# Second and third attention: context in two 128 row blocks that share 64 rows, with the 64 row rests of paired products side by side ahead of a pair of scores

## What was changed

The context now lies in two blocks of 128 channels, 0 to 127 and 64 to 191, which share 64. Two steps form a pair. The first takes a 128 row product from block 0 and its rest of 64 rows from the upper half of block 1; the second takes a 128 row product from block 1 and its rest from the lower half of block 0. The two rests of a pair are then in different halves of the partitions. The 128 row products (`pair_blocks`) stand ahead of the turned probabilities, the rests (`pair_rests`) directly ahead of the next pair of scores. The third chunk of context rows is split by value columns into two halves that form a pair (second attention) or ride in the bank of the whole chunks (third). The last value pair has its rests at the start of the next batch, and the query step moves behind the output projection. ScalarE's copies follow the new order.

The core of the diff:

```diff
+REST = DC - P
+BLOCKS = ((0, P), (REST, DC))
...
-EARLY = ((0, 1, 5), (0, 1, 2), (0, 1, 2), (0, 1, 2))
-GROUPS = (
-    ((2, 6, 8, 3), (4, 9, 10, 7)),
-    ((3, 4), (5, 6), (7,), (8,)),
-    ((3, 4), (5, 6)),
-    ((3, 4),),
-)
-STEPS = tuple(len(e) + sum(len(g) for g in gs) for e, gs in zip(EARLY, GROUPS))
+EARLY = {0: (0, 1, 5), 3: (0, 1, 2)}
+GROUPS = {0: ((2, 6, 8, 3), (4, 9, 10, 7)), 3: ((3, 4),)}
+X_STEP, Q_STEP = 0, 3
+KEY_PAIRS = {1: ((1, 2), (4, 5)), 2: ((1, 2),)}
+VALUE_PAIRS = {1: ((6, 7), (8, 9)), 2: ((4, 5),)}
+STEPS = (11, 10, 6, 5)
...
-KEYS_FIRST = (1, 3, 4, 5, 6, 7, 8, 0, 2)
+KEYS_FIRST = (1, 2, 4, 5, 6, 7, 8, 9, 0, 3)
...
+def late_values(L, t):
+    return () if L == 1 and isinstance(t, int) and t == 0 else VALUE_PAIRS[L][-1]
+def beside_scores(L, p):
+    return (KEY_PAIRS[L] + VALUE_PAIRS[L])[p - 1]
+def copied_by(L, t):
+    return STEPS[L] if L == 1 and isinstance(t, int) and t == 0 else VALUE_PAIRS[L][-1][0]
...
+        def two_blocks(phase, name):
+            src = a[name]
+            w = sb(name, [P, 2, src.shape[-1]])
+            for r, (lo, hi) in enumerate(BLOCKS):
+                loads.append((phase, w[:, r, :], src[lo:hi, :]))
+            return w
...
-        wk = [None] + [resident(2 * L, n, 2, HALF) for L, n in ((1, "L1_Wk"), (2, "L2_WkT"))]
+        wk = [None] + [two_blocks(2 * L, n) for L, n in ((1, "L1_Wk"), (2, "L2_WkT"))]
...
-        wv = [None] + [resident(2 * L, n, 2, HALF) for L, n in ((1, "L1_Wv"), (2, "L2_WvT"), (3, "L3_Wv"))]
+        wv = [None] + [two_blocks(2 * L, n) for L, n in ((1, "L1_Wv"), (2, "L2_WvT"))] + [resident(6, "L3_Wv", 2, HALF)]
...
-        def vv(L, j):
-            n = 512 if L == 1 else 256
-            return V[j][:, 0:CHUNKS[L] * n].rearrange("p (c n) -> p c n", n=n)
+        def values_to(L, j, n):
+            r = n % 2
+            if L == 2:
+                return V[j][:, 384 * r:384 * (r + 1)]
+            if n < 8:
+                return V[j][:, 512 * r:512 * (r + 1)]
+            return V[j][:, 1024 + 256 * r:1024 + 256 * (r + 1)]
+        def values_of(L, j, c, h):
+            if L == 1:
+                at = 512 * c + 64 * h
+            elif c < 2:
+                at = 384 * c + 64 * h
+            else:
+                at = 384 * (h // 2) + 256 + 64 * (h % 2)
+            return V[j][:, at:at + 64]
...
-                        for c in range(2):
-                            sp.dma_start(CT[j][0:CW[c], c, 0:NC],
-                                         src[:, c * HALF:c * HALF + CW[c], :].rearrange("o p n -> p (o n)")
+                        for r, (lo, hi) in enumerate(BLOCKS):
+                            sp.dma_start(CT[j][:, r, 0:NC], src[:, lo:hi, :].rearrange("o p n -> p (o n)")
                                          ).then_inc((s.ctx_in0, s.ctx_in1)[j].sem, 16)
...
                 def prepare(t, j):
                     for n in steps_of(L, t):
-                        step(t, j, n)
+                        if L == 3 or n not in late_values(L, t):
+                            step(t, j, n)
                 def attend(t, j, more):
                     started = not (isinstance(t, int) and t == 0)
                         exp(t, j, 0)
                         if started:
                             v_copy(t - 1, 1 - j)
-                    else:
-                        exp(t, j, 0)
-                        exp(t, j, 1)
-                        if started:
-                            o_copy(t - 1, 1 - j)
-                    for n in EARLY[L]:
-                        if more and not (L == 3 and n == 0):
-                            step(t + 1, 1 - j, n)
-                    if PAIRS[L] == 0:
-                        for h in range(H):
-                            for n in GROUPS[L][h]:
-                                if more:
-                                    step(t + 1, 1 - j, n)
-                            if h + 2 < H:
-                                exp(t, j, h + 2)
-                    for p in range(PAIRS[L]):
-                        if p + 1 < PAIRS[L]:
-                            exp(t, j, 2 * p + 2)
-                            exp(t, j, 2 * p + 3)
-                        for n in GROUPS[L][p]:
+                        for n in EARLY[L][1:] + GROUPS[L][0]:
                             if more:
                                 step(t + 1, 1 - j, n)
+                        return
+                    for n in late_values(L, t):
+                        step(t, j, n)
+                    if more:
+                        step(t + 1, 1 - j, X_STEP)
+                    exp(t, j, 0)
+                    exp(t, j, 1)
+                    if started:
+                        o_copy(t - 1, 1 - j)
+                    for p in range(1, PAIRS[L]):
+                        if more:
+                            for n in beside_scores(L, p):
+                                step(t + 1, 1 - j, n)
+                        exp(t, j, 2 * p)
+                        exp(t, j, 2 * p + 1)
+                        if more and p == 1:
+                            step(t + 1, 1 - j, Q_STEP)
...
+                def part_of(t, j, n, r, rest):
+                    c = 1 - r if rest else r
+                    lo, hi = (REST * c, REST * (c + 1)) if rest else (0, P)
+                    dst = step_bank(L, t, j, n)
+                    if n in sum(KEY_PAIRS[L], ()):
+                        m = sum(KEY_PAIRS[L], ()).index(n)
+                        return ((dst[:, 0:NC], wk[L][lo:hi, c, m * P:(m + 1) * P], CT[j][lo:hi, c, 0:NC]),)
+                    last = CT[j][lo:hi, c, 2 * P:3 * P]
+                    if L == 1 and n >= 8:
+                        return ((dst[:, 0:256], last, wv[1][lo:hi, c, 256 * r:256 * (r + 1)]),)
+                    whole = (dst[:, 0:VN], CT[j][lo:hi, c, r * P:(r + 1) * P], wv[L][lo:hi, c, 0:VN])
+                    if L == 1:
+                        return (whole,)
+                    return (whole, (dst[:, 256:384], last, wv[2][lo:hi, c, P * r:P * (r + 1)]))
+                def pair_blocks(t, j, pair):
+                    for r, n in enumerate(pair):
+                        wait_for(pe, s.copied, STEPS[L] * t + place_of(L, t, n) - 1)
+                        if n == KEY_PAIRS[L][0][0]:
+                            wait_for(pe, (s.ctx_in0, s.ctx_in1)[j], 32 * (t // 2 + 1))
+                        for i, (to, lhs, rhs) in enumerate(part_of(t, j, n, r, False)):
+                            nc.tensor.matmul(to, lhs, rhs, start=(i == 0), stop=False, skip_group_check=True)
+                def pair_rests(t, j, pair):
+                    parts = [part_of(t, j, n, r, True) for r, n in enumerate(pair)]
+                    for i in range(len(parts[0])):
+                        for r in range(2):
+                            to, lhs, rhs = parts[r][i]
+                            ins = nc.tensor.matmul(to, lhs, rhs, start=False, stop=True, skip_group_check=True)
+                            if i == len(parts[0]) - 1:
+                                ins.then_inc(s.proj.sem, 1)
...
+                    elif h == 0 and L == 3:
+                        wait_for(pe, s.copied, STEPS[L] * (t + 1))
                     elif h == 0:
-                        wait_for(pe, s.copied, STEPS[L] * (t + 1))
+                        wait_for(pe, s.copied, STEPS[L] * t + copied_by(L, t))
...
+                    if h == 0 and L in (1, 2):
+                        wait_for(pe, s.copied, STEPS[L] * (t + 1))
                     if h == 0:
...
+                    if L == 2:
+                        step(t, j, X_STEP)
+                    for pair in KEY_PAIRS[L]:
+                        pair_blocks(t, j, pair)
+                        pair_rests(t, j, pair)
+                    if L == 2:
+                        step(t, j, Q_STEP)
+                    for pair in VALUE_PAIRS[L]:
+                        pair_blocks(t, j, pair)
+                        if pair != late_values(L, t):
+                            pair_rests(t, j, pair)
+                    if L == 1:
+                        step(t, j, X_STEP)
+                        step(t, j, Q_STEP)
+                def fourth_attend(t, j, more):
                     started = not (isinstance(t, int) and t == 0)
                     scores(t, j, 0)
-                    if H > 1:
-                        scores(t, j, 1)
                     if started:
                         o_turn(t - 1, 1 - j)
                     for n in EARLY[L]:
                         if more:
                             step(t + 1, 1 - j, n)
-                        if L == 3 and n == 0 and started:
+                        if n == 0 and started:
                             value(t - 1, 1 - j)
-                    if L == 3 and started:
+                    if started:
                         project(t - 1, 1 - j)
-                    if PAIRS[L] == 0:
-                        probs_turn(t, j, 0)
-                        for h in range(H):
-                            if h + 2 < H:
```

(74 more changed lines are left out.)

## The computation

```python
def _L1_xattn_ref(x, context, Wq, Wk, Wv, Wo, bo):        # second: 8 heads of 64
    q = (x @ Wq).reshape(B, S, HEADS, DIM_HEAD).transpose(0, 2, 1, 3)
    k = (context @ Wk).reshape(B, L, HEADS, DIM_HEAD).transpose(0, 2, 1, 3)
    v = (context @ Wv).reshape(B, L, HEADS, DIM_HEAD).transpose(0, 2, 1, 3)
    attn = jax.nn.softmax(jnp.einsum('bhsd,bhld->bhsl', q, k) * scale, axis=-1)
    out = jnp.einsum('bhsl,bhld->bhsd', attn, v)
    return out.transpose(0, 2, 1, 3).reshape(B, S, INNER) @ Wo + bo

# third: the same form with 4 heads of 64 and transposed weights (kp = kv @ Wk.T, vp = kv @ Wv.T)

x = x + jnp.tanh(g_xattn[1]) * _L1_xattn_ref(_layernorm(x), ctx_768, ...)
x = x + jnp.tanh(g_xattn[2]) * _L2_xattn_ref(_layernorm(x), ctx_768, ...)
```

## Where the time went without the edit

| | before |
|---|---|
| time, median of 3 runs | 1802.91 us (1797.72 to 1804.09) |
| span of the profiled execution | 1796.9 us |
| TensorE busy | 1619.2 us (90%) |
| VectorE busy | 981.3 us (55%) |
| ScalarE busy | 624.8 us (35%) |
| share of the chain that ended last: TensorE | 73% |
| key products of both stages (L2352) | 619.1 to 1364.2 us of the span |
| copy of turned probabilities, VectorE (L1551) | 490 ns each, 272 of them |

### Profiler output for the unedited kernel

The page is one execution under the profiler, slowest core; times in us unless marked ns, Lnnn a source line. Parts: engine busy times, 40 slices in busy tenths (PEclk is TensorE's granted clock), DMA queues, the critical chain, the costliest instruction groups (busy, mean ns, idle before and its releaser), DMA issues.

```text
span 1796.9 us, 31011 instructions
## 1 busy us (share of the span) xinstructions
PE 1619.2 (90%) x9150; PEld 1153.7 (64%) x9150; DVE 981.3 (55%) x3200; ACT 624.8 (35%) x1772; POOL 333.5 (19%) x465
## 2 busy tenths in 40 slices
PE   6898899859999999999999999799998998887787
PEld 2555555659999866666666667567776446665555
DVE  4778787542222244444444435645555666884764
ACT  3555555412323233333333333133332004552232
POOL 4555555320000130000000000100000122333000
PEclk8999999869999989999999989899998999998887
DMA  4000005248999610000000000100000001310000
GB/s 109 15 18 20 20 19 146 65 138 298 321 327 319 232 41 13 7 12 12 12 12 6 1 4 16 31 26 19 19 25 1 27 25 35 91 56 1 1 19 19
DMA packets 86297, 115.80 MB, mean 64 GB/s; under 512 B 16610, under 2 KB 77762, under 8 KB 81090
## 3 DMA queue, kind: packets, MB, share of 16 engines
q1 hardware_dynamic: 82722, 110.43, 19.1%
q0 software_dynamic: 2432, 4.34, 0.8%
q10 hardware_dynamic: 1056, 0.01, 0.0%
HBM read 104.51 MB, written 6.95 MB: 62 GB/s over the span
## 4 chain that ended last, share of the span: by engine, by line
PE 73%; issue 9%; DVE 7%; ACT 4%; DMA 2%; POOL 2%; ACTq 1%; SPq 0%; DVEq 0%; POOLq 0%
PE bank L2293 14%; PE bank L2406 8%; PE bank L2589 7%; PE bank L2379 5%; PE bank L2682 5%; PE bank L2352 5%; PE bank L2390 4%; PE bank L2436 4%; PE bank L2603 3%; PE bank L2344 3%; PE bank L2635 3%; PE bank L2651 3%; PE bank L2754 2%; DMA work<-in_F_b1c 2%; DVE work L1542 1%
## 5 line engine op out<-in xcount | busy, mean ns | idle before, releaser
L1052 ACT ACTIVATE work<-bank,work 100x361 f32<-100x361 f32 (+1 forms) x272 | 158.9, 591 | 253.5 <-DVE work L1542 231.6
L1551 DVE COPY work<-bank 128x300 f32<-128x300 f32 (+1 forms) x272 | 123.2, 490 | 175.6 <-PE bank L2390 174.9
L2406 PEld LDWEIGHTS bank<-work 128*100 128x100 f32 x1760 | 185.4, 171 | 45.5 <-issue 31.4
L2406 PE MATMUL bank<-work 128*100 128x64 f32 (+1 forms) x1760 | 188.2, 258 | 4.2 <-DVE work L1551 4.2
L2589 PE MATMUL bank<-work 128*128 128x128 f32 x1216 | 144.4, 277 | 3.7 <-DMA work<-in_F_b1c 3.7
L1905 DVE SCALAR_TENSOR_TENSOR work<-bank,work 128x128 f32<-128x128 f32 x160 | 56.1, 351 | 163.8 <-PE bank L2589 151.6
L2589 PEld LDWEIGHTS bank<-work 128*128 128x128 f32 x1216 | 142.0, 193 | 5.3 <-issue 3.5
L1542 DVE TENSOR_REDUCE work<-bank 100x1 f32<-100x361 f32 x208 | 101.8, 528 | 70.9 <-PE bank L2379 65.7
L823 POOL TENSOR_TENSOR work<-work,neg_half 100x1 f32<-100x1 f32 x96 | 52.5, 547 | 391.8 <-DVE work L1498 390.1
L2379 PE MATMUL bank<-work 64*100 64x361 f32 (+1 forms) x512 | 119.0, 542 | 1.1 <-ACT work L1037 0.6
L2293 PE MATMUL bank<-L_WkvT,work 96*128 96x512 f32 x192 | 98.2, 637 | 15.8 <-ACT work L1013 14.9
(11 more groups left out here) (306 smaller groups left out, 2907.9 us busy)
## 6 DMA issues: line engine op xcount, KB each, us to landing
work<-in_F_w SPq DMA_DIRECT2D x58, 1024.0 KB, 5.5
work<-in_ctxT SPq DMA_DIRECT2D x64, 135.4 KB, 2.1
work<-in_ctx SPq DMA_DIRECT2D x32, 192.0 KB, 2.5
work<-in_F_b SPq DMA_DIRECT2D x20, 128.0 KB, 5.8
work<-sorted_x SPq DMA_DIRECT2D x20, 128.0 KB, 2.5
sorted_y<-work SPq DMA_DIRECT2D x20, 128.0 KB, 5.3
work<-in_ctx SPq DMA_DIRECT2D x32, 78.8 KB, 2.4
F_weight<-in_F_w SPq DMA_DIRECT2D x2, 1024.0 KB
```

The source lines that it names most:

```text
L1052: nc.scalar.activation(pr[:, 0:NK], S_bank[k][0:T, 0:NK], ACT.Exp, bias=nmax[k][0:T, :], accum_out=rsum[j][0:T, h:h + 1]).then_inc(s.exped ...
L1551: nc.vector.tensor_copy(PT[k][:, 0:CH, :], PT_bank[k][:, 0:CH * T].rearrange("p (c t) -> p c t", c=CH)).then_inc(s.probs_copied.sem, 1)
L2406: ins = nc.tensor.matmul(to, PT[k][:, c, :], values, start=(c == 0), stop=(c == CH - 1))
```

## Expected

TensorE was taken to bound the second attention. Savings of 38 us there and 24 us in the third attention, less 12 us of charges, gave 50 us: 1753 us predicted, range 1735 to 1782.

## Timing with the edit

The kernel now needs 3.2% less time.

| | before | after |
|---|---|---|
| time, median | 1800.32 us (1793.74 to 1804.09, 4 runs) | 1742.68 us (1735.69 to 1747.38, 4 runs) |
| ratio to before | | 0.9678, 95% interval 0.964 to 0.9716 |
| span of the profiled execution | 1796.9 us | 1733.9 us |
| first key product of the second attention | 619.09 us | 613.51 us |
| from there to the first key product of the third | 544.2 us | 508.4 us |

The account below looks back on a forecast made before the run.

Parts of the forecast that it names:

- The bound: Second attention: TensorE is the bound, busy 97.14 of 100 us, against VectorE 44.08 and ScalarE 35.93.
- What the overlap saves: Rests overlapping as scores do save 2.4 us a batch in the second attention, about 1.1 us in the third.
- No further drain: Rests directly ahead of scores: no further drain of the array expected, so no cost charged.
- The query's wait: Third attention: the query product waits 0.56 us for ScalarE's copy; coming much later, it loses most of this.
- The new wait: Last pair of heads, weighed right behind its turned probabilities, waits for VectorE's copy: 0.3 us a batch, both stages, 10 us.
- further few us for exponentials and weight loads: A few us charged against the gain for tighter exponentials and more weight loads.
- The number of batches: Savings taken over 16 batches: 2.4 us each in the second attention, 38 us; about 1.5 in the third, 24 us.

## Looking back

### Why the forecast held, and which of its sizes were off

The main cause is shown: the change makes two 64 row products of a pair run at once in opposite halves of the array's rows. The forecast took this from the scores of the kernel before, where four records of a side by side pair cost 0.79 us and four records on 96 rows 1.31 us. In the changed kernel the four records of a pair's rests cost 0.71 us beside 1.27 us for the pair's 128 row products. With both rests of a pair put into the same half of the rows, in the same order and with products of the same size, the kernel took 1790.56 us (ratio 0.9957 to the kernel before), where the changed kernel took 1742.68 us (ratio 0.9678); with the old halves of 96 channels in the new order it took 1797.85 us (ratio 1.0016), no less than before. The Trainium skill, TensorEngine Tiling (Array Packing), section Tiling Modes, says that different tiles can load weights and multiply in parallel; the traces agree, 0.71 us for 1.27.

Point by point:

- **The bound.** The forecast said that TensorE bounds the second attention, so that time taken from it shortens a batch. It is busy 97.14 of 100 us before and 98.47 after, and a batch went from 25.34 to 22.60 us.
- **What the overlap saves.** Forecast were 2.4 us a batch in the second attention (0.6 for each of two pairs of key steps, 0.8 for the two whole value chunks, 0.4 for the third chunk) and 1.1 us in the third. Read from start to start, kernel before against changed kernel, a key pair saved 0.64 us, the whole value chunks 0.70 and the third chunk 0.27: 2 x 0.64 + 0.70 + 0.27 = 2.25 us. The third attention saved 0.61 us on its key pair and 0.49 on its values, 1.10 us. So the key pairs and the third attention held, and the values of the second attention were put 0.23 us too high.
- **No further drain, because rests stand next to scores.** This held: beside the rests a pair of scores costs 0.70 us, no more than the 0.79 us before. The place counts for more than was thought: with the rests behind their 128 row products, away from the scores but still overlapping, the kernel took 1768.38 us (ratio 0.9838), which leaves about half of the gain. The same four groups (128 row products, rests, turned probabilities, scores) took 3.62 us there and 3.30 us in the changed kernel. The Trainium skill, TensorEngine Tiling (Array Packing), section Tiling Modes, Key Properties, says that a change of tiling mode drains TensorE; these runs agree that a change costs, 0.06 to 0.10 us on each of the four groups, but a drain itself is not seen in a trace.
- **The query's wait.** Only the third attention's wait of the query product for ScalarE's copy, 0.56 us, was counted, worth 0.4 us a batch. This is the step that was mis-sized most: the second attention also lost its waits for the copied `x` (6.5 us in all) and of the turned output for VectorE (3.9 us), and with the third attention's 9.2 us the new order took away 19.6 us of waits.
- **The new wait.** Charged were 0.3 us a batch for weighing the last pair of heads straight behind its turned probabilities; measured are 0.31 us, 14 times in each stage, 8.7 us. Of the further few us for exponentials and weight loads, those for exponentials did not show: TensorE waits for ScalarE's exponentials only in the last batch of each stage, 1.0 us, and did so before (0.8 and 1.0 us). Weight loads were not read apart.
- **The number of batches.** The sum took 16 batches at the full saving. From one batch's first scores to the next's, the second attention took 354.3 us before and 316.0 us after for the 14 spaces behind the first, 38.3 us less, but its first batch got 1.6 us longer; the third attention took 198.0 us before and 178.3 us after for all 15 spaces, 19.7 us less. Together that is 56.4 us, nearly the whole 57.6 us between the medians. The forecast of 50 us was 8 us short: a batch of both stages gained 2.74 + 1.30 = 4.04 us where the sum has 50 us over 16 batches, 3.1 us, by the waits left out and the charges that did not come. That it came so close is in part luck, as the first batch of the second attention and the values, both counted too high, make up for some of it.

In the first batch of the second attention time is given back: the next batch's scores come 45.5 us behind the first key product in the changed kernel (613.51 to 659.00), TensorE being busy 34.6 us of it, and 43.9 us in the kernel before (619.09 to 662.98), with 40.3 us busy. The timeline of all engines in the changed kernel, just ahead of the first weighed values (start us, us, engine, line, operation, idle before):

```profile
640.07 1.01 POOL L832 DMA_INDIRECT work<-sorted_y,work  x1 [0.30 <-issue]
641.10 0.59 POOL L860 TENSOR_TENSOR work<-work,neg_half 100x1 f32<-100x1 f32 x1
641.72 0.41 DVE L1541 TENSOR_SCALAR work<-X,work 100x256 f32<-100x256 f32 x1 [8.96 <-issue]
642.05 0.84 DVE L1588 COPY work<-bank 128x300 f32<-128x300 f32 x2
642.57 0.57 PEld L2472 LDWEIGHTS bank<-work 128*100 128x100 f32 x3 [4.76 <-DVE work L1588]
```

TensorE waits 4.59 us for VectorE's copy (L1588), VectorE sits 8.96 us ahead of the normalization of the next `x` (L1541), and the reciprocal root that it needs (L860) runs on GpSimd behind a row of gathers for the phase before (L832). TensorE reaches this place with less work done, two key steps of the next batch for three before, and the gathers end when they end: the first weighed values come 29.1 us behind the first key product (642.57 less 613.51), 29.8 us in the kernel before (648.85 less 619.09). That the gathers set this is read from the trace; moving them was not tried.

### What to carry to other kernels

Where TensorE is the bound and a contraction has 192 rows, cut it into a 128 row product and a rest of 64, lay the data so that the rests of two steps sit in opposite halves of the partitions, and run them together, each into its own bank as here: 1.98 us for a pair of key steps instead of 2.62. Other lengths, and one bank for both, were not tried. Put such half-row products next to others of their kind: about half of the gain here hung on the place, by the ratios 0.9838 and 0.9678. When steps move, list the waits that go (19.6 us here) and those that come (13.3 us), and count only the batches that run undisturbed.

### What the runs showed of the hardware that was not expected

Products on different halves of the rows did not keep the order of the program. In the kernel with both rests of a pair on the upper half, the two score records for the lower half started at 786.41 and 786.79 us, the first of them 0.02 us behind the first rest record, while three more rest records that stand ahead of them in the program started from 786.80 us on. What counted there was the longer of the two lines: six records on the upper half made rests and scores 2.02 us, four on each half in the changed kernel 1.41 us, 0.30 us for each record more. With the rests of the whole value chunks, 512 columns wide, it was 2.51 us against 1.66 us.
